# A gated copy of out_W for batch 4 in a one-core linear-attention block, and its store placed before batch 3's

### Which function is being tuned?

```python
xn = layer_norm(x, norm_g, norm_b)
q, k, v = xn @ Wq + bq, xn @ Wk + bk, xn @ Wv + bv      # 16 heads of 16
q = softmax(q, axis=-1); k = softmax(k, axis=1)          # k over the tokens
ctx = einsum('bnhd,bnhl->bhdl', k, v)
y = einsum('bnhd,bhdl->bnhl', q, ctx).reshape(B, T, D)
scale, shift = split(silu(emb) @ emb_W + emb_b, 2)
h = layer_norm(y, sn_g, sn_b) * (1.0 + scale) + shift
h = silu(h) @ out_W + out_b
return x + gate_msa * h                                  # one gate row per batch
```

### What was edited?

Batch 4 (`L - 3`) gets a fourth gated set of out_W. GpSimd makes the product in step 5 and the lo part in step 6, and ScalarE the hi part in step 5. `finish_next(L - 3)` stands where `gate_o(L - 3)` stood on VectorE, the addition of batch 4 leaves the end of GpSimd's program, and SyncE stores batch 4 before batch 3. The semaphore counts follow.

```diff
--- before.py
+++ after.py
@@ -50,9 +50,9 @@
         w_hi = {n: sb(f"w{n}_hi", [P, C, D], F32R) for n in "qkvo"}
         w_lo = {n: sb(f"w{n}_lo", [P, C, D], F32R) for n in "qkvo"}
 
-        wg_f = {n: sb(f"wg{n}_f", [P, C, D]) for n in (B - 3, B - 2, B - 1)}
-        w_hi.update({n: sb(f"wg{n}_hi", [P, C, D], F32R) for n in (B - 3, B - 2, B - 1)})
-        w_lo.update({n: sb(f"wg{n}_lo", [P, C, D], F32R) for n in (B - 3, B - 2, B - 1)})
+        wg_f = {n: sb(f"wg{n}_f", [P, C, D]) for n in range(B - 4, B)}
+        w_hi.update({n: sb(f"wg{n}_hi", [P, C, D], F32R) for n in range(B - 4, B)})
+        w_lo.update({n: sb(f"wg{n}_lo", [P, C, D], F32R) for n in range(B - 4, B)})
         emb_sb = sb("emb_sb", [P, C, 2 * D])
         NV = 2 * B + 14
         vec = sb("vec", [P, NV])
@@ -196,11 +196,11 @@
             sp.dma_start(gate_bc[:, :, :].rearrange("p b d -> p (b d)"),
                          cond.rearrange("b d -> (b d)").partition_broadcast(P)).then_inc(gate_in, 16)
             sp.dma_start(outb_bc[:, :], out_b.partition_broadcast(P)).then_inc(gate_in, 16)
-            for b in (0, 1, 2, 3, L - 2, L - 3, L - 1):
-                if b < L - 2:
+            for b in (0, 1, 2, 4, 3, 5, 6):
+                if b < L - 3:
                     sp.wait_ge(res_done, b + 1)
                 else:
-                    sp.wait_ge(next_done, b - (L - 2) + 1)
+                    sp.wait_ge(next_done, b - (L - 3) + 1)
                 sp.dma_start(out_dram[:, b, :, :], x_all[:, b, :, :]).then_inc(stored, 16)
             sp.wait_ge(stored, 16 * L)
 
@@ -402,12 +402,12 @@
                 if b == 0:
                     pe.wait_ge(w_hi_done["o"], 1)
                     pe.wait_ge(w_lo_done["o"], 1)
-                if b == L - 2:
-                    pe.wait_ge(wg_lo_done, 3)
+                if b in (L - 3, L - 2):
+                    pe.wait_ge(wg_lo_done, b - (L - 3) + 3)
                 for t in tiles:
                     toks = slice(t * P, (t + 1) * P)
                     ins = project_tok(out_bank[b][:, t, :], lambda c: s_hi[:, b, c, toks],
-                                      lambda c: s_lo[:, b, c, toks], b if b >= L - 2 else "o")
+                                      lambda c: s_lo[:, b, c, toks], b if b >= L - 3 else "o")
                 if T - 1 in tiles:
                     ins.then_inc(o_mm, 1)
 
@@ -736,7 +736,7 @@
             normalise_last(1)
             gate_o(L - 4)
             split_s(L - 1)
-            gate_o(L - 3)
+            finish_next(L - 3)
             split_s_last(0)
             finish_next(L - 2)
             split_s_last(1)
@@ -890,10 +890,10 @@
                 moments_y(b - 1)
                 if b >= 2:
                     half_h(b - 2)
-                if b in (2, 3):
-                    act.wait_ge(wg_f_done, b - 1)
-                    nc.scalar.activation(w_hi[L - 3 + b][:, :, :], wg_f[L - 3 + b][:, :, :],
-                                         ACT.Identity).then_inc(wg_hi_done, 1)
+                if b in (2, 3, 5):
+                    n = {2: L - 1, 3: L, 5: L - 3}[b]
+                    act.wait_ge(wg_f_done, {2: 1, 3: 2, 5: 3}[b])
+                    nc.scalar.activation(w_hi[n][:, :, :], wg_f[n][:, :, :], ACT.Identity).then_inc(wg_hi_done, 1)
                 if b == 2:
                     act.wait_ge(affine_done, 2)
                     nc.scalar.activation(h_full[:, :, :], h_scale[:, L - 2:B, :], ACT.Identity,
@@ -908,7 +908,7 @@
             copy_ek(L)
             exp_q(L)
             mask_rec(L)
-            act.wait_ge(wg_f_done, 3)
+            act.wait_ge(wg_f_done, 4)
             nc.scalar.activation(w_hi[L - 2][:, :, :], wg_f[L - 2][:, :, :], ACT.Identity).then_inc(wg_hi_done, 1)
             nc.scalar.preload_act_table(ACT.Silu)
             act.wait_ge(full_done, 2)
@@ -992,7 +992,7 @@
                                         ALU.mult).then_inc(wg_f_done, 1)
 
             def gated_weight_lo(b):
-                pool.wait_ge(wg_hi_done, 3 if b == L - 2 else b - (L - 2))
+                pool.wait_ge(wg_hi_done, {L - 1: 1, L: 2, L - 3: 3, L - 2: 4}[b])
                 nc.gpsimd.tensor_tensor(w_lo[b][:, :, :], wg_f[b][:, :, :], w_hi[b][:, :, :].bitcast(F32),
                                         ALU.subtract).then_inc(wg_lo_done, 1)
 
@@ -1041,6 +1041,10 @@
                     pool.wait_ge(gate_in, 32)
                 for r in res_at.get(b, ()):
                     residual(r)
+                if b == 5:
+                    gated_weight(L - 3)
+                if b == 6:
+                    gated_weight_lo(L - 3)
                 power_y(b - 1)
                 normalise_y(b - 1)
                 if b in (1, 2):
@@ -1058,7 +1062,7 @@
                 pool.wait_ge(ve_l_done, t + 1)
                 nc.gpsimd.tensor_tensor(rstd_l[:, t:t + 1], ve_l[:, t:t + 1], minus_half[:, t:t + 1],
                                         ALU.pow).then_inc(rstd_l_done, 1)
-            for b in range(L - 5, L - 2):
+            for b in range(L - 5, L - 3):
                 add_residual(b)
```

### What did one profiled run look like?

How to read it: one execution, slowest core, us unless ns; L and a number is a source line. 1 busy time by engine, 2 the same in 40 slices (tenths; PEclk the granted TensorE clock), 3 DMA queues, 4 the chain that set the end, 5 groups by cost and what they waited for, 6 DMA issues and landing times.

```text
span 89.7 us, 2075 instructions
## 1 busy us (share of the span) xinstructions
PE 85.3 (95%) x690; PEld 83.3 (93%) x690; DVE 69.8 (78%) x176; ACT 56.3 (63%) x156; POOL 64.5 (72%) x107
## 2 busy tenths in 40 slices
PE   5999999999999999999999999999999999989960
PEld 5987799999999999999999999999999999979950
DVE  0356999679998499799979969497849747899970
ACT  1405245927835879997897694928582859809600
POOL 6450056286999999899989989499939994777910
PEclk9999999999999999999999999999999999999999
DMA  0999999100000000000000000002000110000396
GB/s 6 324 325 318 382 410 375 37 0 0 0 4 0 11 0 4 0 0 0 0 7 0 0 0 0 7 0 108 9 0 0 57 64 4 7 0 0 117 370 215
DMA packets 4188, 7.09 MB, mean 79 GB/s; under 512 B 465, under 2 KB 1873, under 8 KB 4050
## 3 DMA queue, kind: packets, MB, share of 16 engines
q1 hardware_dynamic: 3744, 6.69, 20.8%
q10 hardware_dynamic: 434, 0.28, 1.0%
HBM read 4.87 MB, written 2.10 MB: 78 GB/s over the span
## 4 chain that ended last, share of the span: by engine, by line
PE 87%; POOL 4%; ACT 2%; issue 2%; DVE 0%; POOLq 0%; ACTq 0%
PE ps_y L369 7%; PE ps_y L382 6%; PE ps_v L299 6%; PE ps_v L303 6%; PE ps_v L301 6%; PE ps_q L301 5%; PE ps_q L303 5%; PE ps_q L299 5%; PE ps_x L238 4%; PE ps_k L289 4%; PE ps_k L292 4%; PE ps_k L225 4%; PE ps_k L290 4%; PE ps_t L339 3%; PE ps_x L351 3%; PE ps_s L395 3%
## 5 line engine op out<-in xcount | busy, mean ns | idle before, releaser
L931 POOL TENSOR_TENSOR rstd<-ve,minus_half 128x2 f32<-128x2 f32 x8 | 5.6, 698 | 8.7 <-ACT nm L783 8.4
L979 POOL TENSOR_TENSOR x_all<-x_all,gob 128x512 f32<-128x512 f32 x8 | 10.3, 1282 | 0.6
L941 POOL TENSOR_SCALAR xhat<-x_all,rstd,nmr 128x256 f32<-128x256 f32 x14 | 8.1, 590 | 2.0 <-PE ps_x L238 1.8
L508 DVE BATCH_NORM_STATS2 st<-x_all 128x6 f32<-128x256 f32 x16 | 5.9, 412 | 3.7 <-DMA x_all<-in_x 3.7
L382 PE MATMUL ps_y<-ctx_bd,eq 128*128 128x136 f32 x64 | 8.7, 279 | 0.0
L520 DVE SCALAR_TENSOR_TENSOR xt_lo<-ps_x,xt_hi 128x512 fp32r<-128x512 f32 x8 | 5.5, 692 | 3.6 <-ACT xt_hi L753 3.6
L968 POOL TENSOR_SCALAR yhat<-y,rstd,nmr 128x256 f32<-128x256 f32 x14 | 7.7, 560 | 0.7
L382 PEld LDWEIGHTS ps_y<-ctx_bd,eq 128*128 128x128 f32 x64 | 8.0, 190 | 0.0
L289 PE MATMUL ps_k<-xt_hi,wk_hi 128*128 128x256 f32 x28 | 7.9, 304 | 0.0
L547 DVE TENSOR_REDUCE qmax<-ps_q 128x32 f32<-128x512 f32 x8 | 5.4, 675 | 3.2 <-PE ps_q L303 3.2
L766 ACT ACTIVATE ek<-ps_k,nkmax 128x256 f32<-128x256 f32 x16 | 7.5, 479 | 0.6 <-DVE nkmax L537 0.6
(11 more groups left out here) (181 smaller groups left out, 289.5 us busy)
## 6 DMA issues: line engine op xcount, KB each, us to landing
out<-x_all SPq DMA_DIRECT2D x7, 256.0 KB, 2.1
x_all<-in_x SPq DMA_DIRECT2D x1, 1024.0 KB, 8.6
gate_bc<-in_cond SPq DMA_DIRECT2D x1, 1024.0 KB, 10.0
x_all<-in_x SPq DMA_DIRECT2D x2, 256.0 KB, 3.9
emb_sb<-in_emb_W SPq DMA_DIRECT2D x1, 512.0 KB, 5.9
x_all<-in_x SPq DMA_DIRECT2D x1, 512.0 KB, 6.3
wk_raw<-in_Wk SPq DMA_DIRECT2D x1, 256.0 KB, 3.1
wv_raw<-in_Wv SPq DMA_DIRECT2D x1, 256.0 KB, 4.0
```

The lines of the kernel that those rows point to most:

```text
L941: ins = nc.gpsimd.tensor_scalar(xhat[:, t, :], x_all[:, b, t, :], rstd1[:, b, t:t + 1], nmr1[:, b, t:t + 1], ALU.mult, ALU.add)
L979: nc.gpsimd.tensor_tensor(x_all[:, b, :, :], x_all[:, b, :, :], gob[:, :].unsqueeze(1).to_broadcast([P, T, D]), ALU.add).then_inc(xres_don ...
```

### How long did it take before?

| | |
|---|---|
| median of 3 runs | 91.41 us (91.05 to 91.47) |
| the profiled execution's own time | 91.43 us |
| its span | 89.7 us |
| busy: PE, DVE, ACT, POOL | 85.3, 69.8, 56.3, 64.5 us |

### Did it help?

The edit hardly moved the run time (-0.41%).

| | before | after |
|---|---|---|
| median of 15 runs each | 91.28 us (91.05 to 91.59) | 90.97 us (90.81 to 91.32) |
| the profiled execution's own time | 91.43 us | 90.99 us |
| its span | 89.7 us | 89.3 us |

The ratio after to before is 0.9959, with a 95% interval of 0.9946 to 0.9972: 0.31 us less.

A forecast was written before the change was run, and what follows sets the result against it. TensorE until its last product at about 86.7 us, then the draining stores, were taken to bound the kernel; only the drain could give time back. 91.41 - 0.35 gave about 91.05 us, range 90.75 to 91.4.

The forecast's parts named there:

- TensorE sets nothing new: TensorE's instructions stay as they are, its last product ending at about 86.7 us; only the drain can give time back.
- The shift of the drain: In the final stores, batch 4's store goes first, so the full DMA stretch starts at 84.9, not 85.25 us: 0.35 us earlier.
- The floor: Earliest end batch 7's second half allows: ready 87.12 us, 0.87 delay, about 0.35 for 128 KB; 88.34 us, 0.46 below 88.8.
- The new work in the loop: Two GpSimd operations of about 1.26 us and a ScalarE copy of about 0.6 just fit idle times of 1.31, 1.53, 1.60.
- the way to the other side: Copy or GpSimd pieces overrun their gaps, holding up TensorE by a copy's length: 91.7 us; slower by over 0.5%: 0.07.

### Why was the prediction right, and which term was mis-sized?

**The main cause.** The kernel ended with a drain of stores that kept the DMA engines full, so its end hung on the moment at which the drain's first store could begin. With the new order that store is batch 4's, finished by one VectorE operation at 83.93 us, and not batch 3's, which waits for GpSimd until about 84.38 us in the kernel before. The time from the last VectorE operation to the last byte fell from 1.76 to 1.40 us, and the measured time by 0.31 us, from 91.28 to 90.97 us (ratio 0.9959, 0.9946 to 0.9972). With the order of the stores alone put back the changed kernel took 1.0003 (0.9985 to 1.0022) of the time before, its tail 1.73 us.

**TensorE sets nothing new.** The prediction said that TensorE's instructions stay as they are, so only the drain can give time back. The count of products is the same, 690, the granted clock is 1.00 in both profiled executions, and TensorE's last product ends at 86.60 us against 86.68, in an execution that stands 0.09 us earlier as a whole.

**The shift of the drain.** Predicted was 0.35 us: the first store of the full stretch ready at 84.02 instead of 84.38 us, with bytes 0.87 us later. Measured: batch 4 is ready at 83.93 us, and the full stretch begins near 84.8 us, again 0.87 us later; the tail is 0.36 us shorter. The full stretch lasts as long as before, 3.63 us (85.25 to 88.88) and 3.64 us (84.80 to 88.44): it was moved, not shortened. In the trace after, the issuing instruction starts 0.03 us behind the VectorE operation, at 83.96 us, and takes 0.33 us; the bytes come 0.84 us after its start and 0.51 us after its end. The Trainium skill, "DMA: Bandwidth & Descriptors", Specifications, puts the first byte of a DMA issued from the sync or scalar path at about 0.6 us. That lies between the 0.51 and the 0.84 us; a sum like the prediction's needs the whole 0.87 us. In the full stretch of the kernel before, SyncE's queue alone held the 16 DMA engines at a share of 1.03 and 381 GB/s from 86.0 to 87.95 us, and ScalarE's queue alone at 1.03 and 341 GB/s from 88.20 to 88.72 us. The Trainium skill, "Trainium Kernel Development and Optimization", Key Constraints, has DMAs from the queues of different engines run on the same 16 DMA engines and interleave. That either queue alone fills the engines fits the first half of this; the interleaving does not show here, and the measurement decides: ScalarE's store issued at 86.45 us moved no byte before 87.95 us.

**The floor was the mis-sized term.** The floor is the earliest end that the second half of batch 7 allows, since its result comes last. The prediction allowed 0.87 us of delay and 0.35 us, at 370 GB/s, for the last 128 KB, and so saw 0.46 us of room, more than the shift. Where a store was left out and the last half of batch 7 moved nearly alone, it took 0.54 us, not 0.35. The floor is therefore 0.87 + 0.54 = 1.41 us after the last VectorE operation, and from the tail of 1.76 us there were 0.35 us to win, all of which the change took. The runs show it: the kernel before without batch 4's store took 90.83 us (tail 1.41 us); the changed kernel without it took 90.94 us (tail 1.41 us), against 90.97 us with it (tail 1.40 us). The medians of 90.83 and 90.97 us would allow up to about 0.1 us more room, but their intervals overlap (0.9929 to 0.9963 and 0.9946 to 0.9972 of the time before). That shift and room came out equal, 0.36 and 0.35 us with slices of 0.04 us, is luck: had the floor been later still, the forecast gain would not have fitted. The total has a second offset: it started from 91.41 us, a median of three runs, where 15 runs gave 91.28 us, so 0.35 us less is 90.93 us and not 91.05; measured were 90.97 us.

**The new work in the loop.** The prediction put two GpSimd operations of about 1.26 us and a ScalarE copy of about 0.6 us into idle times of 1.31, 1.53 and 1.60 us, and named an overrun, 91.7 us, as the way to the other side. They took 1.29, 1.29 and 0.64 us, and what follows them kept its place; the first one left 0.07 us of idle time. Made but not used, the fourth set left the kernel at 91.27 us, 0.9993 (0.9976 to 1.0009) of the time before.

**Not tried.** Batch 4's store ahead of batch 3's without a gated set would wait for GpSimd's third addition (85.64 us), so the set is what lets it go first; this is argued from the timeline and was not run.

### What carries over to other kernels?

Where the last stores keep the DMA engines full, look for the gap just ahead of that stretch: what counts is when its first store is ready, and an order of stores by time of readiness can close the gap. Count the gain only down to the floor, which is the last result's own time plus its delay and transfer, with a rate read from a small transfer and not from a full stream. Work that makes this possible is free while it fits into idle time ahead of a wait, but read that idle time to a tenth of a microsecond: here one gap of 1.31 us held a piece of 1.29.

### What did the runs show of the hardware that was not expected?

**A store behind another queue's backlog.** In the kernel before, ScalarE issued the store of batch 7's first half at 86.45 us, while SyncE's stores kept the DMA engines full. Packets and their queues (q1 is SyncE's, q10 ScalarE's; packets, MB, share of the 16 engines), from 86.0 to 87.95 us and then from 88.20 to 88.72 us:

```profile
DMA packets 401, 0.74 MB, mean 381 GB/s; under 512 B 38, under 2 KB 38, under 8 KB 401
q1 hardware_dynamic: 401, 0.74, 103.2%
...
DMA packets 189, 0.18 MB, mean 341 GB/s; under 512 B 16, under 2 KB 189, under 8 KB 189
q10 hardware_dynamic: 189, 0.18, 102.8%
```

Up to 87.95 us, 1.5 us after the issue, all packets are SyncE's. The second queue did not get a share of the engines beside the first; its bytes came once the stores issued ahead of them were nearly through. What sets this order was not tested.

**Slower small rows.** The same lines show that batch 7's packets, rows of 1 KB, moved at 341 GB/s with the engines full, where the 2 KB rows of whole batches moved at 381 GB/s. They differ in the issuing queue as well, so the row length as the reason is not shown.

**A small transfer's own rate.** Batch 7's second half, 128 KB, took about 0.54 us (1.41 - 0.87) with the DMA engines nearly to itself, 131 KB / 0.54 us = 243 GB/s. Its last slices show the rate falling step by step (205, 180, 77 and 26 GB/s in the kernel before without batch 4's store) with the busy share (6, 5, 2 and 1 tenths): the 16 engines do not end together. At 341 GB/s it would have taken 0.38 us, an estimate from the row above; the other 0.16 us lie in the start and the uneven end of a transfer that stands alone, which no run parts.
